# GpSimd issues each fold one pair ahead of the sums that use it, and the steps around it move

## The diff under test

GpSimd's order in a block changes: the fold of the last block's pair 1, the sums of its pair 0, `spread_blocks`, five gathers, the fold of this block's pair 0, the sums of the last block's pair 1, five gathers. TensorE's pair sums move from steps 3 and 13 to steps 7 and 17, `turn_x0t` from 16 to 14, and the tower from blocks 0 and 1 of a group to blocks 1 and 2. ScalarE fills the places of a tile in the order in which they come free, with a wait for each kind of place.

```diff
-Z2_AT = {15 + i: range(13 * i, 13 * i + 13) for i in range(3)}
+Z2_AT = {i: range(13 * i, 13 * i + 13) for i in range(3)}
...
+        def unit(i):
+
+            return HALF + i if i < HALF else i - 5 if i < 15 else (i - 14) % 5
...
             for n in range(NB):
                 if n:
                     fold(n - 1, 1)
-                fetch(n, slice(0, 3))
+                    sums(n - 1, 0)
+                    spread_blocks(n)
+                fetch(n, slice(0, 5))
+                fold(n, 0)
                 if n:
                     sums(n - 1, 1)
-                fetch(n, slice(3, 5))
-                fold(n, 0)
-                fetch(n, slice(5, 8))
-                sums(n, 0)
-                fetch(n, slice(8, None))
-                if n + 1 < NB:
-                    spread_blocks(n + 1)
+                fetch(n, slice(5, None))
+            sums(NB - 1, 0)
             fold(NB - 1, 1)
             sums(NB - 1, 1)
...
             def multiply(n, p, c):
                 for q in range(2):
-                    begin = HALF + terms_before(c, ACT_CHUNKS)
                     if c == ACT_CHUNKS[0] and n:
                         act.wait_ge(s_fold[p][q], 16 * n)
-                    if begin < TERMS <= begin + len(FIELDS[c]) - 1 and n:
-                        act.wait_ge(s_p2, pair_count(n - 1, p))
                     act.wait_ge(s_part, group_of(n, p, c, q) + 1)
                     part = parts[group_of(n, p, c, q) % PARTS]
                     for k, j in enumerate(FIELDS[c]):
-                        ins = act.activation(terms[p][q][:, (begin + k) % TERMS, :],
+                        i = terms_before(c, ACT_CHUNKS) + k
+                        if i == HALF and n:
+                            act.wait_ge(s_tree, 6 * (PAIRS * (n - 1) + p) + 1 + q)
+                        if i == 15 and n:
+                            act.wait_ge(s_x2, tile_count(n - 1, p, q))
+                        if i == TERMS - 1 and n:
+                            act.wait_ge(s_p2, pair_count(n - 1, p))
+                        ins = act.activation(terms[p][q][:, unit(i), :],
...
-                    if s in (5, 14) and n:
+                    if s in (9, 19) and n:
                         store_pair_sums(n - 1, s // 10)
-                    if s == 18 and more:
+                    if s == 15 and more:
                         store_x0t(n + 1)
...
-                    if s in (3, 13) and n:
-                        if s == 3 and blk == 1 and g:
-                            pe.wait_ge(s_h1out, 4 * g)
...
-                        sum_pairs(n - 1, s // 10)
...
+                    if s == 7 and n:
...
+                        sum_pairs(n - 1, 0)
...
-                    if s == 16 and more:
+                    if s == 14 and more:
...
                         turn_x0t(n + 1)
+                    if s == 17 and n:
...
+                        sum_pairs(n - 1, 1)
                     if g:
-                        if blk == 0 and s in Z2_AT:
+                        if blk == 1 and s in Z2_AT:
                             z2(g - 1, Z2_AT[s])
-                        if blk == 0 and s == 19:
+                        if blk == 1 and s == 10:
+                            pe.wait_ge(s_p2out, 2 * pair_count(n - 1, 0))
                             for i in range(4):
                                 top1(g - 1, i)
-                        if blk == 1 and s == 7:
-                            pe.wait_ge(s_p2out, 2 * pair_count(n - 1, 0))
+                        if blk == 1 and s == 13:
                             for i in range(2):
                                 top2(g - 1, i)
-                        if blk == 1 and s == 10:
+                        if blk == 2 and s == 0:
+                            pe.wait_ge(s_p2out, 2 * pair_count(n - 2, 1))
                             top3(g - 1)
-                    if s == 18 and not more:
-                        sum_pairs(n, 0)
+            sum_pairs(NB - 1, 0)
             g = GROUPS - 1
```

More of the change, by code:

```diff
@@ L461, in _ @@
                         high(n + 1, HIGH_AT[s])
-                    if s in (5, 14) and n:
+                    if s in (9, 19) and n:
                         store_pair_sums(n - 1, s // 10)
-                    if s == 14 and blk == 0 and g:
-                        store_z1(g - 1)
-                    if s == 18 and more:
+                    if s == 15 and more:
                         store_x0t(n + 1)
-                    if s in (7, 10) and blk in (1, 2) and g + 1 < GROUPS:
-                        store_x0(g + 1, 2 * (blk - 1) + (s - 7) // 3)
+                    if s in (3, 12) and blk in (1, 2) and g + 1 < GROUPS:
+                        store_x0(g + 1, 2 * (blk - 1) + s // 12)
                     if s == 16 and more:
                         store_x1(n + 1)
-                    if s == 19 and not more:
-                        store_pair_sums(n, 0)
                     if s == 6 and blk == 3:
@@ L476, in _ @@
                     if g:
-                        if blk == 0 and s == 18:
+                        if blk == 1 and s == 3:
+                            store_z1(g - 1)
                             store_z2(g - 1)
-                        if blk == 1 and s == 1:
+                        if blk == 1 and s == 11:
                             store_h1(g - 1)
-                        if blk == 1 and s == 8:
+                        if blk == 1 and s == 15:
                             store_h2(g - 1)
-                        if blk == 1 and s == 11:
+                        if blk == 2 and s == 1:
                             store_y(g - 1)
+            store_pair_sums(NB - 1, 0)
             store_pair_sums(NB - 1, 1)
@@ L587, in spread_x0 @@
                 if g:
-                    pe.wait_ge(s_p2out, 2 * pair_count(BLOCKS * g - 4 + i // 2, 0))
                     pe.wait_ge(s_x0t, BLOCKS * g - 3 + i // 2 + 1)
@@ L601, in turn_x0t @@
                     pe.wait_ge(s_x0full, 32 * (m // BLOCKS + 1))
-                if m >= 2:
-                    pe.wait_ge(s_p2out, 2 * pair_count(m - 2, 1))
                 for i in range(TILES):
@@ L733, in _ @@
-                    if s in (6, 9) and blk in (1, 2) and g + 1 < GROUPS:
-                        spread_x0(g + 1, 2 * (blk - 1) + (s - 6) // 3)
-                    if s == 16 and more:
-                        turn_x0t(n + 1)
+                    turning = blk in (1, 2) and g + 1 < GROUPS
+                    if s == 2 and turning:
+                        pe.wait_ge(s_p2out, 2 * pair_count(n - 2, 1))
+                        spread_x0(g + 1, 2 * blk - 2)
+                    if s == 7 and n:
+                        if turning:
+                            pe.wait_ge(s_x0, ROUNDS * (g + 1) + 2 * blk - 1)
+                        if blk == 1 and g:
+                            pe.wait_ge(s_z2out, g)
+                        if blk == 2 and g:
+                            pe.wait_ge(s_yout, g)
+                        sum_pairs(n - 1, 0)
@@ new lines, in _ @@
+                    if s == 11 and turning:
+                        pe.wait_ge(s_p2out, 2 * pair_count(n - 1, 0))
+                        spread_x0(g + 1, 2 * blk - 1)
+                    if s == 14 and more:
+                        if n:
+                            pe.wait_ge(s_p2out, 2 * pair_count(n - 1, 0))
+                        if turning:
+                            pe.wait_ge(s_x0, ROUNDS * (g + 1) + 2 * blk)
+                        turn_x0t(n + 1)
+                    if s == 17 and n:
+                        if more:
+                            pe.wait_ge(s_x0t, n + 2)
+                        if blk == 1 and g:
+                            pe.wait_ge(s_h2out, 2 * g)
+                        sum_pairs(n - 1, 1)
```

## What the kernel has to compute

```python
e = jnp.stack([tbl_f[ids[:, f]] for f in range(39)], axis=1)      # 1024 x 39 x 16
Xi, res = e, []
for W, b in ((W0, b0), (W1, b1), (W2, b2)):                       # H = 128 each
    Wr = W.reshape(H, 39, Xi.shape[1])
    Xi = jnp.einsum('hjk,bjd,bkd->bhd', Wr, e, Xi) + b[None, :, None]
    res.append(Xi.sum(axis=2))
h = jnp.concatenate(res + [dense_ctx], axis=1)                    # 1024 x 400
h = jnp.maximum(h @ W_top1 + b_top1, 0.0)                         # 512
h = jnp.maximum(h @ W_top2 + b_top2, 0.0)                         # 256
y = h @ W_top3
```

## Where the time went without the edit

| | |
|---|---|
| time, median of 3 runs | 1438.35 us (1437.32 to 1444.24) |
| time of the profiled execution | 1437.68 us |
| its span | 1435.9 us |
| TensorE matmul busy | 1307.8 us, 91% |
| VectorE busy | 1038.4 us, 72% |
| GpSimd busy | 1004.5 us, 70% |
| ScalarE busy | 958.8 us, 67% |
| chain that ended last | PE 73%, DMA 7%, POOL 6%, issue 5%, DVE 4%, ACT 4% |

### Its profile

One profiled execution on the slowest core, in us unless ns is written; L12 is line 12 of the kernel. 1 busy time (PEld: TensorE's weight loads), 2 busy tenths in 40 slices (PEclk: granted clock), 3 DMA queues, 4 the chain that ended last, 5 costly groups with the idle time before them and its releaser, 6 DMA issues.

```text
span 1435.9 us, 22684 instructions
## 1 busy us (share of the span) xinstructions
PE 1307.8 (91%) x6420; PEld 1044.4 (73%) x6420; DVE 1038.4 (72%) x2952; ACT 958.8 (67%) x3093; POOL 1004.5 (70%) x988
## 2 busy tenths in 40 slices
PE   4189998999989998999999999899989999999996
PEld 3157776877777776787778777777767877788775
DVE  2069887678885887858876788858878587867870
ACT  1047876578774886758765787747867586766881
POOL 7777887867688768876787676877688545544561
PEclk9589999999999999999999999999999999999998
DMA  6145554453654355445455536543564355535441
GB/s 216 23 106 124 109 117 111 103 114 71 143 116 95 86 113 136 105 87 110 100 118 114 114 72 141 123 94 83 113 137 106 84 106 125 120 82 118 86 80 30
DMA packets 66105, 151.84 MB, mean 106 GB/s; under 512 B 17788, under 2 KB 23172, under 8 KB 65178
## 3 DMA queue, kind: packets, MB, share of 16 engines
q0 software_dynamic: 28416, 86.47, 32.3%
q1 hardware_dynamic: 37564, 63.93, 15.8%
HBM read 10.22 MB, written 0.00 MB: 7 GB/s over the span
## 4 chain that ended last, share of the span: by engine, by line
PE 73%; DMA 7%; POOL 6%; issue 5%; DVE 4%; ACT 4%; SPq 1%; DVEq 0%; POOLq 0%; ACTq 0%
PE part L638 18%; PE part L642 16%; PE part L639 16%; PE ps_top L661 5%; DMA terms<-terms 4%; POOL gathered L283 4%; DVE terms L537 3%; PE ps_x L621 3%; PE ps_misc L652 3%; PE ps_x L618 3%; PE ps_x L619 3%; ACT terms L400 2%; PE ps_top L673 2%; DMA x_shifted<-x 1%; POOL terms L311 1%
## 5 line engine op out<-in xcount | busy, mean ns | idle before, releaser
L400 ACT ACTIVATE terms<-part,x_t 128x128 f32<-128x128 f32 x2560 | 699.2, 391 | 322.4 <-PE part L642 307.9
L537 DVE SCALAR_TENSOR_TENSOR terms<-part,x_t,terms 128x128 f32<-128x128 f32 x2304 | 636.0, 341 | 223.8 <-PE part L642 218.5
L638 PE MATMUL part<-w_hi,x_hi 128*128 128x512 f32 (+1 forms) x1280 | 524.9, 410 | 11.1 <-DVE terms L537 8.3
L642 PE MATMUL part<-w_hi,x_lo 128*128 128x512 f32 (+1 forms) x1280 | 501.8, 392 | 0.0
L639 PE MATMUL part<-w_lo,x_hi 128*128 128x512 f32 (+1 forms) x1280 | 501.3, 392 | 0.0
L283 POOL DMA_INDIRECT gathered<-in_tbl,ids x312 | 350.9, 1125 | 89.0 <-issue 82.1
L302 POOL TENSOR_TENSOR terms<-terms 128x640 f32<-128x640 f32 x128 | 216.0, 1688 | 255.3 <-DMA terms<-terms 254.0
L638 PEld LDWEIGHTS part<-w_hi,x_hi 128*128 128x128 f32 x1280 | 243.8, 190 | 91.8 <-DVE terms L537 37.2
L642 PEld LDWEIGHTS part<-w_hi,x_lo 128*128 128x128 f32 x1280 | 243.2, 190 | 52.9 <-DVE x_lo L514 0.3
L639 PEld LDWEIGHTS part<-w_lo,x_hi 128*128 128x128 f32 x1280 | 244.6, 191 | 43.5
L501 DVE TENSOR_TENSOR prods<-x_shifted,x 117x512 f32<-117x512 f32 (+1 forms) x224 | 176.3, 787 | 63.2 <-DMA x_shifted<-x 63.1
(11 more groups left out here) (55 smaller groups left out, 922.7 us busy)
## 6 DMA issues: line engine op xcount, KB each, us to landing
terms<-terms POOLq DMA_DIRECT2D x128, 640.0 KB, 8.5
x_shifted<-x SPq DMA_DIRECT2D x640, 78.0 KB
gathered<-in_tbl,ids POOLq DMA_INDIRECT x312
x<-x SPq DMA_DIRECT2D x14, 312.0 KB
pair_sums<-in_w SPq DMA_DIRECT2D x1, 2496.0 KB, 9.7
w<-in_w SPq DMA_DIRECT2D x1, 2496.0 KB, 15.9
wt<-in_wt SPq DMA_DIRECT2D x1, 768.0 KB, 17.3
wt<-in_wt SPq DMA_DIRECT2D x1, 512.0 KB, 12.9
```

The source lines that it names most:

```text
L400: ins = act.activation(terms[p][q][:, (begin + k) % TERMS, :], part[:, k * H:(k + 1) * H], ACT.Copy, scale=x0_t[n % 2][:, 2 * p + q, j:j + 1])
L537: dve.scalar_tensor_tensor(out=total, in0=parts[group_of(n, p, c, q) % PARTS][:, k * H:(k + 1) * H], scalar=x0_t[n % 2][:, 2 * p + q, j:j ...
L638: pe.matmul(out, hi, w1_hi[:, f, :], start=True, stop=False)
L642: pe.matmul(out, lo, w1_hi[:, f, :], start=False, stop=True).then_inc(s_part, 1)
```

## Forecast, written ahead of the run

The prediction took GpSimd to bound blocks without the tower before the change, and TensorE after it, VectorE close behind. From 63.6 us of pair-sum waits and a 37 us idle estimate it took 43 us: 1438 - 43 = 1395 us, range 1370 to 1414.

## On the chip

Change in run time: +18.5%.

The changed kernel takes 1708.76 us (1703.48 to 1714.08, 4 runs) against 1441.3 us before: the ratio is 1.1848, 95% interval 1.1774 to 1.1922. It is slower by 18%, where a gain of 3% was forecast. (The 1441.3 us are the median of four runs, the 1438.35 above of the first three.)

What follows compares the result with a forecast made beforehand.

Steps and rivals of the forecast that it cites:

- What is left is TensorE, with VectorE close behind: Blocks without the tower: GpSimd stops bounding them, TensorE does; its idle share falls from 4.6% to 1.5%, 37 us.
- The wait that was counted as pure cost: GpSimd's waits for folds to land, 254.0 us, about 4 us in each of 64 pairs, should vanish from its queue.
- The gain that was counted on: TensorE's weight loads at the pair sums: 63.6 us of waiting, part of it going to VectorE; 43 us taken.
- The named way to a slower end: Pair 1's fold awaits ScalarE, which awaits pair 0's sums: 0.4 us more in each of 31 blocks gives 1450 us.

## Looking back

### Why the prediction was wrong

The main cause: GpSimd's adds, which read SBUF, keep VectorE's operations with two SBUF inputs out, and the change made each pair's adds one unbroken run with such an operation arriving at its start. With the adds of the changed kernel replaced by memsets in nearly as long a run, which leaves the sums out, it took 1410.05 us instead of 1708.76, and VectorE's products and their low parts took 310.6 us instead of 728.1 (before the change 365.1).

1. **The step that failed** was "What is left is TensorE, with VectorE close behind", which made TensorE's own work the limit once GpSimd no longer waited for its folds. The sum took VectorE's durations as they were and moved GpSimd's adds freely beside them. It had no term for what the adds do to VectorE, and that term is +363 us of VectorE's time and, with the schedule's gain already taken off, +266 us in the profiled executions (1704.11 - 1437.68).

2. **The wait that was counted as pure cost did a service.** GpSimd's adds waited 254.0 us for the DMAs that fold the terms; that wait stood between the first two adds of a pair, and VectorE's operations went through there in 0.68 us. With the fold issued a pair ahead the wait was 4.9 us, the adds ran on end, and in 52 of the 62 runs one operation was held for 7.3 to 8.6 us, to the end of the run. When a gather was put in after the first two adds, it took mostly 3.85 to 3.90 us, and the kernel 1570.73 us. The trace before had the sign: rows of 1.17 and 1.22 us among the adds, and means of 787 and 843 ns for the products and their low parts, where the median was 683 and 680 ns.

3. **VectorE's delay reached the end because TensorE waits for it twice:** for a freed PSUM bank (37.2 us before, 173.4 after) and for `prods_lo` of layer 0 (14.1 before, 120.6 after). In a middle stretch TensorE was idle 14% of the time and its mean granted clock 0.92, against 4.6% and 0.98 before. Of the 266 us, TensorE's idle time makes 192 (128.0 before, 320.4 after); the other 74 are longer busy time (1307.8 and 1381.9), beside a mean granted clock of 0.901 instead of 0.969 (the first of each three matmuls of layer 1 took 428 instead of 410 ns in the mean).

4. **The gain that was counted on was there, and somewhat too large in the sum.** The sum had TensorE's wait for GpSimd at the pair sums vanish, 63.6 us of its weight loads, with a part of it going to waits for VectorE, and took 43 us; by TensorE's idle share, falling from 4.6% in a middle stretch to 1.5%, it had 37. With the memsets in the place of the adds the schedule was worth 1442.76 - 1410.05 = 33 us. In that run's profile TensorE's matmuls waited 6.0 us at the pair sums instead of 39.5, but 40.1 us for VectorE's terms instead of 8.3, so that most of it did go to VectorE. TensorE's idle time fell by 13 us only (128.0 to 115.3); the rest of the gain is shorter busy time (1307.8 to 1293.1), and in the middle stretch, 620 to 780 us, TensorE was still idle 4.1%. The 33 us are rather an upper bound: the memset kernel is also rid of the 55 us (365.1 - 310.6) by which the products and their low parts were already longer in the kernel before.

5. **The named way to a slower end was not the one.** It was a loop: the fold ahead of the sums waits for ScalarE, and ScalarE for the sums. GpSimd does wait for ScalarE's step 8 or 18 ahead of each fold, 633.1 us in all; but with the memsets it waited 431.1 us there and the kernel was faster than before. That wait has another effect, though: GpSimd starts each run when ScalarE's step ends, and 52 of the 60 long operations of VectorE began 0.05 to 0.09 us after the first add. Nor do the moved steps and ScalarE's new waits cost the time, since that kernel has them all.

6. The Trainium skill, in "SBUF — State Buffer", section "Who interferes with whom", says that a VectorE instruction with two SBUF inputs contends with a GpSimd instruction that reads SBUF, and not with one that only writes it. The runs agree: mostly 7.3 to 8.6 us beside the adds, 0.68 us beside the memsets. Where the memsets stood for the adds, the only operations held (16, of 0.87 to 1.14 us) had met GpSimd's one multiply in the run, which reads SBUF. That it is the reading that counts, and not the arithmetic, rests on that section; no run parts the two. In its section "Summary: rules for kernel authors" it says that the second of two such instructions to issue is blocked until the first finishes; here the hold lasted over eight or nine instructions of GpSimd, and by the records five operations that began 0.23 us ahead of the first add were held too, for 4.56 to 4.58 us.

What stays open is why a waiting operation often gets in between two adds when the run follows a gather or a wait, and seldom when it follows the fold (8 of the 60 in the changed kernel). With one gather between fold and sums the kernel took 1502.4 us, and most operations got in after the second or third add, but some only at the end. With the sums put ahead of the folds it took 1444 to 1473 us, with 13 operations over 2.5 us left. A tiny memset in between changed nothing (1705.6 us). Behind the fold the records of successive adds overlap by some 0.3 us (1.85 us each, started 1.5 us apart), behind a gather by 0.1 or less; that goes with it, and nothing here shows that it causes it. The memsets' records overlap as much, and they held nothing. The moment at which VectorE's operation comes was not varied by itself. With the sums ahead of the folds it went with the length: 6.4 to 7.3 us for those that came 0.1 us ahead of the first add, 3.1 to 3.6 us for those that came just after it. It doesn't decide alone: in the changed kernel an operation that came 0.92 us after the first add was still held for 7.77 us, to the end of the run.

### What to carry to other kernels

Before a wait on one engine is taken away, ask what another engine does in it: a run of GpSimd adds on SBUF that is parted by a wait or a gather can be cheap beside VectorE, and dear when it is unbroken. Look in the profile for a VectorE group with two SBUF inputs whose mean lies above its median; held operations show in the maximum first. A sum that moves work on one engine should have a term for the durations on the engine that shares something with it.

### What the runs showed of the hardware

- An operation of VectorE with both inputs in SBUF that came at the start of a run of GpSimd adds right behind a fold was in 52 of 60 cases held to the end of the run, over eight or nine instructions: 8.58 us for one that takes 0.68 alone. Operations with their first input in PSUM were not: 0.27 us each amid the adds.
- GpSimd memsets, in a run nearly as long (7.26 us against 8.08), held nothing: 0.68 us for each of 52 operations that came at its start.
- The profile counts the time that an operation is held as VectorE's busy time: 1038.4 us before, 1406.7 after, with the same instructions.
- Against the kernel with the memsets, VectorE's products and their low parts took 417.5 us more (728.1 - 310.6), and the kernel 294 us more (1704.11 - 1410.17). Against the kernel before it was 363 us and 266 us, with the gain of the new order taken off.
